# Attention on one core: units of one query tile for four heads in place of units of one head for four query tiles

### What does this kernel compute?

```python
g_slc = sigmoid(hidden_states @ Wgslc.T)
g_swa = sigmoid(hidden_states @ Wgswa.T)
q = _rope((hidden_states @ Wq.T).reshape(b, sl, H, D), cos, sin)     # 16 heads
k = _rope((hidden_states @ Wk.T).reshape(b, sl, HKV, D), cos, sin)   # 4 key heads
v = (hidden_states @ Wv.T).reshape(b, sl, HKV, D)                    # each serves 4 query heads
...
scores = einsum('bhsd,bhtd->bhst', q, k) * scale
scores = where(causal, scores, -inf)
attn = einsum('bhst,bhtd->bhsd', softmax(scores), v)
g = (g_slc + g_swa).transpose(0, 2, 1)[..., None]
out = (g * attn).transpose(0, 2, 1, 3).reshape(b, sl, H * D)
return out @ Wo.T
```

### What does the change do?

A unit becomes one tile of 128 queries for the four heads of the key head: slots 0 to 3 are tile 0 of heads 0 to 3, slots 4 to 7 tile 1, and so on, so that the tiles grow by 128 keys every four slots. `probT` holds the four heads side by side, and one run of products over 512 columns covers a unit, once in four slots, ahead of that slot's transposes instead of behind them. The runs are as long as the causal row: unit u has u + 1 key tiles. All EVENTS stand at odd slots, the four first queries of a step are made in the step before (`q` has room for eight), and START makes five projections instead of three. Unrounded weights share buffers in pairs, and the first cuts of wv and wo come behind the start's rotations. Of the output quarters only one is left for the end.

```diff
-    EVENTS = {1: ("q", 2, 0), 3: ("v", 0, 0), 5: ("q", 3, 0), 7: ("o", 2, -1), 9: ("k", 1, 0), 11: ("q", 4, 0),
-              13: ("v", 1, 0), 15: ("q", 5, 0), 17: ("o", 3, -1), 19: ("q", 6, 0), 21: ("q", 7, 0),
-              23: ("o", 0, 0), 25: ("k", 0, 1), 27: ("q", 0, 1), 29: ("q", 1, 1), 30: ("o", 1, 0)}
+    EVENTS = {1: ("k", 1, 0), 3: ("q", 4, 0), 5: ("v", 0, 0), 7: ("o", 3, -1), 9: ("q", 5, 0), 11: ("q", 6, 0),
+              13: ("q", 7, 0), 15: ("o", 0, 0), 17: ("v", 1, 0), 19: ("k", 0, 1), 21: ("q", 0, 1), 23: ("o", 1, 0),
+              25: ("q", 1, 1), 27: ("q", 2, 1), 29: ("q", 3, 1), 31: ("o", 2, 0)}
-    START = [("k", 0), ("q", 0), ("q", 1)]
+    START = [("k", 0), ("q", 0), ("q", 1), ("q", 2), ("q", 3)]
...
-            at = slot + 2 if what == "k" else max(slot + 2, TB * (which + UNITS * ahead) - TB - 1)
-            CUTS[at] = (what, which, ahead)
-    WK_AT, WQ_AT, WO_AT = 10, 22, 18
+            CUTS[slot + 2] = (what, which, ahead)
+    WK_AT, WQ_AT, WO_AT = 9, 18, 9
...
-        q = Split(pool, "q", [P, 2, BLK])
+        q = Split(pool, "q", [P, 2, HG, BLK])
...
-        oT = Split(pool, "headsT", [P, 2, HG, BLK])
+        OB = 4
+        oT = Split(pool, "headsT", [P, OB, HG * P])
...
         def tile(n):
-            u = n // TB
-            return u, u % HG, u // HG, u // HG * TB + n % TB
+            i = n // HG
+            return i, n % HG, i // TB, i
...
                 def outputs(g, quarter, hk):
-                    c = quarter // 2
                     pe.wait_ge(s_wl["wo"], hk + 1)
-                    pe.wait_ge(s_ol, g * UNITS + HG * (c + 1))
+                    pe.wait_ge(s_ol, g * UNITS + 2 * quarter + 2)
                     for t in range(2):
-                        cols = slice((quarter % 2 * 2 + t) * P, (quarter % 2 * 2 + t + 1) * P)
+                        u = 2 * quarter + t
                         for h in range(HG):
-                            ins = matmul_split(pe, bank[:, t * D:(t + 1) * D], oT[:, c, h, cols], wo[:, h, :],
-                                               h == 0, h == HG - 1)
+                            ins = matmul_split(pe, bank[:, t * D:(t + 1) * D], oT[:, u % OB, h * P:(h + 1) * P],
+                                               wo[:, h, :], h == 0, h == HG - 1)
...
-                def pv(g, u, half):
-                    c = u // HG
-                    pe.wait_ge(s_pl, through(g, TB * u + 2 * half + 1))
-                    if u % HG == 0 and half == 0:
+                def pv(g, u):
+                    c, last_head = u // TB, HG * u + HG - 1
+                    if u % TB == 0:
                         pe.wait_ge(s_vl, g * 2 + c + 1)
                     pe.wait_ge(s_ol, g * UNITS + u)
-                    first, end = 2 * half * P, 2 * (half + 1) * P
-                    last_key = TB * c + 2 * half + 1
-                    for j in range(last_key + 1):
-                        lo = max(first, (j - TB * c) * P)
-                        ins = matmul_split(pe, pv_bank[:, lo:end], v[:, j, :], pT[:, j, lo:end], j == 0, j == last_key)
+                    for part, lo, width in parts(last_head):
+                        pe.wait_ge(s_pl, g * NP + part + 1)
+                        for j in range(lo, lo + width):
+                            ins = matmul_split(pe, pv_bank[:, :], v[:, j, :], pT[:, j, :], j == 0, j == u)
                     ins.then_inc(s_pv, 1)
...
+                        if s % HG == HG - 1:
+                            if s >= 2 * HG - 1:
+                                pv(g, s // HG - 1)
+                            elif not first:
+                                pv(g - 1, UNITS - 1)
                         if s >= LAG:
                             turn_tile(g, s - LAG)
                         elif not first:
                             turn_tile(g - 1, s - LAG + SLOTS)
-                        if s % 2:
-                            if s > TB:
-                                pv(g, s // TB - 1, s % TB // 2)
-                            elif not first:
-                                pv(g - 1, UNITS - 1, s % TB // 2)
...
                 def prob_hi(g, n):
                     u, h, c, i = tile(n)
-                    act.wait_ge(s_pv, (g * UNITS + u) * 2 - 1 + n % TB // 2)
+                    act.wait_ge(s_pv, g * UNITS + u)
```

More of the change, by code:

```diff
@@ L1336, in attention @@
         raw_k, wk = pool.sb("wk", [P, KD, DH]), Split(pool, "wk", [P, KD, DH])
-        raw_v, wv = pool.sb("wv", [P, KD, DH]), Split(pool, "wv", [P, KD, DH])
-        raw_o, wo = pool.sb("wo", [P, HG, D]), Split(pool, "wo", [P, HG, D])
+        raw_v, wv = raw_k, Split(pool, "wv", [P, KD, DH])
+        raw_o, wo = raw_q.rearrange("p k f -> p (k f)").rearrange("p (h d) -> p h d", h=HG), Split(pool, "wo", [P, HG, D])
         cos, sin = pool.sb("cos", [P, L]), pool.sb("sin", [P, L])
         later = pool.sb("later_keys", [P, P], BF16)
-        both = pool.sb("both_gates", [P, NT, 2 * H])
+        both = prob[:, 0, 0:NT * 2 * H].rearrange("p (t g) -> p t g", t=NT)
         gate = pool.sb("gate", [P, NT, H])
@@ L1452, in _, with load @@
                 sp.dma_start(raw_gate[:, :, :], w["gate_w"].rearrange("(k p) e -> p k e", p=P)).then_inc(s_gw, 16)
[L1454 to L1457, removed]
+                def load(names, h, room=None):
+                    for n, per, before, more in (("wk", DH, "wv", 0), ("wq", HG * DH, "wo", 0), ("wv", DH, "wk", 1),
+                                                 ("wo", HG * DH, "wq", 1)):
+                        if n not in names:
+                            continue
+                        if room or more:
+                            sp.wait_ge(s_wl[before], h + more)
                         raw = weights[n][0]
@@ L1463, in load @@
                         sp.dma_start(raw[:, :, :], src).then_inc(s_ld[n], 16)
-                load(0, None)
+                load(("wk", "wq"), 0)
                 sp.dma_start(cos[:, :], w["cos"]).then_inc(s_tab, 16)
                 sp.dma_start(sin[:, :], w["sin"]).then_inc(s_tab, 16)
+                load(("wv", "wo"), 0)
                 with sp.Fori(1, HKV) as h:
-                    load(h, h)
+                    load(("wk", "wq", "wv", "wo"), h, True)
             def act_cut_weight(act, n, hk):
@@ L1488, in _ @@
                 take_rest(pl, wgate.lo[:, :, :], raw_gate[:, :, :], wgate.hi[:, :, :]).then_inc(logits.s_w, 1)
-                for n in ("wk", "wq", "wv", "wo"):
+                for n in ("wk", "wq"):
                     pool_cut_weight(pl, n, 0)
@@ L1506, in cut @@
                     pl.wait_ge(s_rh, m)
-                    dst = q[:, which % 2, :] if what == "q" else (k0[:, b, :], k1[:, :])[which]
+                    dst = q[:, which // HG, which % HG, :] if what == "q" else (k0[:, b, :], k1[:, :])[which]
                     take_rest(pl, dst[1], roped[:, :], dst[0]).then_inc(s_rl, 1)
@@ L1522, in _ @@
                     cut(start_count(i), 0, what, which)
+                for n in ("wv", "wo"):
+                    pool_cut_weight(pl, n, 0)
                 def step(g, b, hk, first, last):
@@ L1556, in _ @@
             def _(pe):
-                prime(pe, (s_pj, NR - len(START)), (s_vp, 2), (s_sc, SLOTS), (s_tr, NP), (s_pv, 2 * UNITS), (s_op, 4))
+                prime(pe, (s_pj, NR - len(START)), (s_vp, 2), (s_sc, SLOTS), (s_tr, NP), (s_pv, UNITS), (s_op, 4))
                 def bank_free(g, s, first, last):
@@ L1608, in scores @@
                     u, h, c, i = tile(n)
-                    if n % TB == 0:
-                        pe.wait_ge(s_rl, rope_count(g, "q", u))
+                    if i % TB == 0:
+                        pe.wait_ge(s_rl, rope_count(g, "q", c * HG + h))
                     if n == HG * TB:
@@ L1614, in scores @@
                     dst = score[n % 2]
-                    lhs = q[:, u % 2, i % TB * P:(i % TB + 1) * P]
+                    lhs = q[:, c, h, i % TB * P:(i % TB + 1) * P]
                     for kb in range(c + 1):
@@ L1655, in _ @@
                 logits.pe_turn(pe)
+                for i in range(NBLK - 1, len(START)):
+                    start_project(i)
                 norm.wait(pe)
@@ L1688, in tail @@
                         turn_tile(g, n)
-                    pv(g, UNITS - 1, 0)
-                    pv(g, UNITS - 1, 1)
-                    outputs(g, 2, hk)
+                    pv(g, UNITS - 1)
                     pe.wait_ge(s_xa, g * 4 + 3)
@@ L1713, in cut @@
                     if what == "q":
-                        act.wait_ge(s_sc, g * SLOTS + TB * (which - 1))
-                        dst = q.hi[:, which % 2, :]
+                        c = which // HG
+                        act.wait_ge(s_sc, g * SLOTS if c else (g - 1) * SLOTS + HG * TB)
+                        dst = q.hi[:, c, which % HG, :]
                     elif which == 0:
@@ L1725, in v_hi @@
                     act.wait_ge(s_vp, g * 2 + c + 1)
-                    act.wait_ge(s_pv, g * 2 * UNITS)
```

(32 more changed lines are left out.)

### What did one profiled run look like?

The page is one execution under the profiler, slowest core; times in us unless marked ns, Lnnn a source line. Parts: engine busy times, 40 slices in busy tenths (PEclk is TensorE's granted clock), DMA queues, the critical chain, the costliest instruction groups (busy, mean ns, idle before and its releaser), DMA issues. The chain is left out here.

```text
span 2498.9 us, 35697 instructions
## 1 busy us (share of the span) xinstructions
PE 2205.1 (88%) x11932; PEld 1672.1 (67%) x11932; DVE 1730.6 (69%) x3391; ACT 1159.0 (46%) x2269; POOL 1167.1 (47%) x1035
## 2 busy tenths in 40 slices
PE   5988969999999999999969889899897989877798
PEld 4776757888888888888857677678332433323587
DVE  6444257677766777777654442577889989899776
ACT  4333135555555555555533332332566555745331
POOL 2122236566665656566312212152267676767241
PEclk8999979999999999999979999899799989989899
DMA  3000010000000000000020000000000000000101
GB/s 106 1 1 1 1 60 1 1 14 1 10 4 12 10 1 1 1 1 1 1 72 1 1 1 1 28 26 3 27 1 0 1 0 1 0 1 0 34 20 34
DMA packets 26169, 30.04 MB, mean 12 GB/s; under 512 B 5745, under 2 KB 23409, under 8 KB 25986
## 3 DMA queue, kind: packets, MB, share of 16 engines
q1 hardware_dynamic: 25986, 27.73, 3.5%
HBM read 25.63 MB, written 2.10 MB: 11 GB/s over the span
## 5 line engine op out<-in xcount | busy, mean ns | idle before, releaser
L2082 POOL TENSOR_TENSOR mamba_state_times_C<-mamba_state,mamba_C_on_all 128x512 f32<-128x512 f32 x256 | 340.4, 1351 | 162.4 <-DVE mamba_state L2546 117.1
L103 POOL TENSOR_TENSOR gffn_hiddenT_lo<-gffn_gate_up,gffn_hiddenT_hi 128x512 fp32r<-128x512 f32 x88 | 114.0, 1296 | 462.8 <-ACT gffn_hiddenT_hi L768 462.8
L1515 POOL TENSOR_SCALAR attn_prob<-attn_prob,attn_inv_row_sum,attn_step_gate 128x256 f32<-128x256 f32 (+7 forms) x256 | 210.6, 824 | 252.7 <-DVE attn_inv_row_sum L1830 250.5
L1741 ACT CAST attn_probT_hi<-banks 128x512 fp32r<-128x512 f32 (+3 forms) x384 | 172.2, 484 | 235.9 <-PE banks L1629 235.9
L2155 PE MATMUL banks<-mamba_state_times_C,all_ident 128*128 128x512 f32 x512 | 273.8, 636 | 7.0 <-POOL mamba_state_times_C L2082 5.6
L103 DVE TENSOR_TENSOR attn_probT_lo<-banks,attn_probT_hi 128x512 fp32r<-128x512 f32 (+3 forms) x384 | 200.0, 548 | 63.1 <-ACT attn_probT_hi L1741 61.9
L1823 DVE TENSOR_REDUCE attn_row_max<-banks 128x1 f32<-128x256 f32 (+7 forms) x256 | 192.0, 750 | 65.8 <-PE banks L1620 62.6
L1733 ACT ACTIVATE attn_prob<-banks,attn_minus_max 128x256 f32<-128x256 f32 (+7 forms) x256 | 192.3, 751 | 39.3 <-DVE attn_minus_max L1825 38.7
L2374 ACT ACTIVATE banks<-mamba_delta,mamba_A 128x512 f32<-128x512 f32 x244 | 168.2, 691 | 66.6 <-DVE mamba_state L2546 64.9
L107 PE MATMUL banks<-attn_probT_hi,attn_v_hi 128*128 128x256 f32 (+1 forms) x640 | 184.3, 288 | 15.5 <-DVE attn_probT_lo L103 15.5
L1629 PE MATMUL banks<-all_ident,attn_prob 128*128 128x128 f32 x1152 | 173.0, 277 | 17.6 <-DVE attn_probT_lo L103 17.6
(11 more groups left out here) (404 smaller groups left out, 6621.2 us busy)
## 6 DMA issues: line engine op xcount, KB each, us to landing
rffn_w<-in_f_w SPq DMA_DIRECT2D x16, 256.0 KB, 2.9
gffn_raw_w<-in_f_gate_proj_w SPq DMA_DIRECT2D x2, 1408.0 KB, 6.6
gffn_raw_w<-in_f_up_proj_w SPq DMA_DIRECT2D x2, 1408.0 KB, 9.5
gffn_raw_w<-in_f_down_proj_w SPq DMA_DIRECT2D x2, 1408.0 KB, 6.4
all_x<-in_x SPq DMA_DIRECT2D x4, 512.0 KB, 11.0
attn_wq<-in_at_wq SPq DMA_DIRECT2D x4, 512.0 KB, 4.0
attn_wo<-in_at_wo SPq DMA_DIRECT2D x4, 512.0 KB, 3.8
rffn_w<-in_f_w SPq DMA_DIRECT2D x16, 128.0 KB, 2.8
```

Source lines behind the costliest of these rows:

```text
L103: return eng.tensor_tensor(lo, value, hi.bitcast(F32), ALU.subtract)
L1515: pl.tensor_scalar(pr, pr, rden[:, n:n + 1], step_gate[:, b, i, h:h + 1], ALU.mult, ALU.mult).then_inc(s_sp, 1)
L1741: act.copy(pT.hi[:, lo:lo + width, i % TB * P:(i % TB + 1) * P], turn[part % 2][:, 0:width * P].rearrange("p (j q) -> p j q", j=width)).th ...
L2082: pl.tensor_tensor(hc[:, g % HCR, :], h[:, g % HR, :], call[:, g // C % 2, :], ALU.mult).then_inc(s_hc, 1)
```

### What were the times without the change?

| what | value |
|---|---|
| median of 3 runs | 2501.85 us (2492.83 to 2507.18) |
| the profiled execution, its time and its span | 2500.69 us, 2498.9 us |
| PE, DVE, ACT, POOL busy over the span | 88%, 69%, 46%, 47% |
| PE busy from 600 to 700 us (attention) | 96.45 us of 100 |
| DVE, ACT, POOL busy from 600 to 700 us | 74.99, 56.32, 62.93 us |
| granted TensorE clock from 600 to 700 us | 1.00 |
| first and last exponential of attention | 363.6 and 1238.4 us |

### Did it help?

New time over old: 1.0294, so slower.

The changed kernel takes 2573.49 us (median; 2571.94 to 2575.02) where the kernel before takes 2499.81 us: ratio 1.0294, 95% interval 1.0263 to 1.0326. It is 74 us slower. The profiled execution has a span of 2572.6 us against 2498.9 us.

The account below looks back on a forecast made before the run. The prediction took TensorE to bound attention, busy 95 to 96 of every 100 us, and summed its time and waits: -14 -10 -7 +5 +5 = -21, about 2480 us, range 2460 to 2506.

Parts of the forecast that it names:

- Fewer and wider products save TensorE 24 us: Products of probabilities and values: 240 matmuls a step become 108 of 512 columns; 14 us from narrow matmuls, 10 from switches.
- switches behind transposes: First split product behind transposes takes 0.20 us where 0.12 is usual; 128 such switches go, saving 10 us.
- The wait for the values' copy goes, 7 us: Value projection moves from slot 3 to slot 5; the 7.1 us of waits for its copy should go.
- Two more queries before the first slot, +5 us: At the start: three GpSimd passes each of 1.3 us, 8 us, less 3 from weight cuts moving behind them.
- New waits, 5 us: Between runs of products: VectorE's work about equals TensorE's, so only 5 us of new waits was allowed.
- the danger: Single copy of turned probabilities: next unit's copies wait for up to 24 matmuls (5.6 us), then next run for four tiles.
- 64 us for waits of each run for VectorE's last copy: Rival's term: TensorE waits 1 us at each of the 64 runs for VectorE's last piece.
- its 2540 us: Strongest rival: 64 us of run waits against 31 saved, plus 5 at the start; slower by over 0.5% had chance 0.14.

### Why was the prediction wrong?

It forecast 2480 us and faster; the time is 2573.5 us, ratio 1.0294. The main cause is the order of work around the run of products with the values, on TensorE and on ScalarE: with the products in two halves behind the transposes, and one step of ScalarE's order moved as well, the tile order, events and start left as changed, the kernel took 2505.1 us, 68 of the 74 us back. Below, a step is one batch and key head. It has 32 slots, each one tile of 128 queries of one head. What is given for a step is the mean of the six middle ones of eight.

- **Fewer and wider products save TensorE 24 us (14 for narrow matmuls, 10 for switches behind transposes).** Right in size. From each start to the next, idle time left out, the products with the values take 28.9 us a step before and 25.8 us after; times eight that is 25 us. The two parts were not measured apart.
- **The wait for the values' copy goes, 7 us.** Right: 6.1 us in the six middle steps before, no such wait after.
- **Two more queries before the first slot, +5 us.** Not contradicted: the first mask matmul comes at 361.2 us against 358.1, 3 us later, but in the five other kernels with the same start it comes anywhere from 356.9 to 361.7. The rotation pass that was reckoned at 1348 ns took 1469 on the mean of attention:

```profile
L1502 POOL TENSOR_TENSOR attn_roped<-attn_rope_straight,attn_cos 128x512 f32<-128x512 f32 x80 | 117.5, 1469 | 19.5 <-ACT attn_rope_straight L1712 11.9
```

- **New waits, 5 us, since VectorE's work between two runs about equals TensorE's.** This step failed. What it left out comes to about 100 us: 74 us slower, with the 25 and 7 us that were saved and less 3 at the start. About half of it is idle time: TensorE's rose from 4.9 to 11.1 us a step, 50 us over eight. The other half lies in matmuls that start later with no idle time on record; the lower clock is part of that, and the rest was not told apart: from start to start the output products took 14.4 us a step in place of 11.8, the mask matmuls 3.6 in place of 1.9, the transposes 15.3 in place of 14.1. No row stood behind the equality of the two totals, and two equal totals say nothing of when the work may start. The prediction had named the danger (a run of 5.6 us in which nothing can be copied). Its price for it, 64 us for waits of each run for VectorE's last copy, was not what came: those waits made 14.9 us in the six middle steps, about 20 over eight, and the transposes' waits in them, 19.0 us for VectorE (11.8 before) and 19.0 for GpSimd (none before), were in neither sum. So its 2540 us, with a chance of 0.14, was 33 us short and nearer than the forecast for another reason than the one it gave.

**On TensorE, the run stands ahead of its slot's transposes instead of behind them**, and the turned probabilities, with one buffer, are free only when all four heads are done. While the run lasts, ScalarE and VectorE have nothing to do (4.43 and 5.43 us at the longest run of the fifth step), and that work comes back as waits of TensorE. With the products behind the transposes in halves of 256 columns, and the copies on ScalarE and VectorE in the old order that goes with them, the kernel took 2529.6 us: 44 us back. In the old units (one head, four tiles of queries), the long run ahead of the transposes with its order of copies made 2539.4 us of 2500, at full clock (1.00): 39 us lost without any new tile order. It isn't the run's length alone: halves left ahead of the transposes took 2602.3 us, slower than the long runs, and behind the transposes 73 us less. A long run behind its slot's transposes was not tried, so what length costs in that place stays open, and so does the share of the order of copies, which was always changed along with the place.

**On ScalarE, the cut of a rotated projection is the last thing in a slot**, and at every fourth slot that is behind the copy of the heads, which waits for the whole run. GpSimd does the other half of the cut and stands idle for 5.49 us in the fifth step; its next scaling comes late, and TensorE waits 1.66 us for that. With the cut put ahead of the head copy, long runs kept, the kernel took 2538.7 us: 35 us back. GpSimd's eight waits for the second keys fell from 38.6 to 2.5 us. The kernel before has the late cut too, but it cuts the second keys at slot 11, where the run before it has half as many key tiles; the change moved them to slot 3, behind the longest run. The waits were small before:

```profile
  ACT attn_k_second_hi L1722: 4.1, 5
```

The Trainium skill's page "PSUM — Partial Sum Buffer", section "Engine vs sequencer instructions", says that the queues of ScalarE, VectorE and GpSimd are strictly first in, first out. The trace agrees: the rotated keys were ready when GpSimd's pass ended at 853.27 us, and ScalarE's cut of them started at 858.49, behind the head copy of 857.85.

**The clock made the late cut dearer.** Slots 4 to 7 of the fifth step have a granted clock of 0.76 after the change and 1.00 before:

```profile
858.27:872.25 13.98, 12.03 (x75) 10.90 (x74) 8.19 (x22) 5.51 (x18) 7.38 (x8) 0.76 0.00 0
```
```profile
818.43:829.41 10.98, 9.91 (x77) 8.97 (x75) 7.79 (x21) 5.86 (x17) 6.21 (x7) 1.00 0.00 0
```

Behind the wait of 1.66 us the output products start every 0.21 us, the lower level, in place of 0.12: some 20 of the 24 in a quarter, so about 2 us a step. With the cut put ahead, these four slots took 10.8 us on the mean of the middle steps, against 13.6 after the change, and their mean clock was 0.98 against 0.81.

**The tile order itself was not the cause.** Small tiles stand together in the kernel with both orders put right too, and it lies within 0.5% of the kernel before. But while the late cut stays, the new order and its events do cost: with the halves behind the transposes that kernel is some 27 us slower than the kernel before (ratio 1.0107), and moving the cut as well takes 24 of them away. The place of the events was not tested by itself. Nor does the kernel with both put right get the 25 us of saving: 256 columns a matmul in place of 512 brings the products to 27.2 us a step, and idle time stays at 6.9 us a step against 4.9.

### What carries over to other kernels?

Before a short run is made into a long one, list for each other engine what it can do from its first to its last matmul: what has been issued ahead of it, and which buffers let it go on. Two engines with equal totals can still lose up to the run's length if their orders force them to take turns. In an in-order queue, put what another engine waits for ahead of what waits for the run; here that one move was worth 35 us with the long runs, and 24 us on top of the halves behind the transposes.

### What was not expected of the hardware?

VectorE's sine passes (64x512, two inputs in SBUF) come in pairs, one pair for each rotation. The second of each pair has a median of 685 ns before and 1656 ns after. With the cut put ahead alone it has 686 ns, and with the halves behind the transposes as well 685 ns. It is the same instruction in all four:

```profile
L1812 DVE TENSOR_TENSOR attn_rope_swapped<-attn_rope_straight,attn_sin x80: 684/685/1677, 345.0 to 1204.5; 64x512 f32<-64x512 f32 x80
```
```profile
L1820 DVE TENSOR_TENSOR attn_rope_swapped<-attn_rope_straight,attn_sin x80: 684/1656/2750, 343.5 to 1250.8; 64x512 f32<-64x512 f32 x80
```
```profile
L1824 DVE TENSOR_TENSOR attn_rope_swapped<-attn_rope_straight,attn_sin x80: 684/686/2752, 342.3 to 1217.6; 64x512 f32<-64x512 f32 x80
```
```profile
L1826 DVE TENSOR_TENSOR attn_rope_swapped<-attn_rope_straight,attn_sin x80: 684/685/2745, 341.8 to 1190.9; 64x512 f32<-64x512 f32 x80
```

The slow ones lie beside passes of GpSimd. In the fifth step after the change, the first of a pair starts at 859.91 us while GpSimd makes its half of the cut, which ends at 860.48, and it takes 1.12 us; the second starts at 861.06 while GpSimd's next rotation pass runs, which ends at 862.17, and it takes 1.66 us. Each ends 0.55 us after the pass beside it. The Trainium skill's page "SBUF — State Buffer", section "🔬 SBUF: two separate sides", says that a VectorE operation with two SBUF inputs and a GpSimd operation that reads SBUF share a port pair as an exclusive lock, so that the later one waits. The two durations agree with that: each is the rest of GpSimd's pass and then 0.55 us.

So a late GpSimd cost VectorE busy time as well. Over the six middle steps the sine passes took 98.4 us before and 139.0 us after, while each other kind of VectorE's work stayed within 1 us; that is all of the 33 us by which VectorE is busy longer (the sum is less, since records overlap). With the cut put ahead alone they took 119.3 us. How much of the 74 us this made was not measured by itself.
